# Splitting the first graph's T products by term, and shortening the warming in front of them

### What is the reference?

```python
def L0(x, a, kernel):
    t = einsum('bnm,bmf->bnf', a, x)
    out = relu(einsum('bnf,fd->bnd', t, kernel))
    mask = (sum(x != 0, axis=-1, keepdims=True) > 0)
    return out * mask

def L1(x, adj, Wq_w, Wq_b, Wk_w, Wk_b, Wv_w, Wv_b):
    query = x @ Wq_w.T + Wq_b
    keyt  = x @ Wk_w.T + Wk_b
    value = x @ Wv_w.T + Wv_b
    weight = adj * exp(einsum('bqd,bkd->bqk', query, keyt))
    weight = weight / sum(weight, axis=2, keepdims=True)
    return einsum('bqk,bkd->bqd', weight, value)

x = layernorm(x + L0(x, adj, L0_gnn_kernel))
x = layernorm(x + L1(x, adj, ...))
```

### Which lines change?

In `make_first_t` the six products of a block are ordered by term, not by chunk. The first term (x_h by adj_h) waits for x_h and adj_h alone, the second (x_h by adj_l) for adj_l besides, and the third (x_l by adj_h) for x_l besides. The wait for x_h in front of four warming products is gone with them, and of the two behind the wait for adj_h one is left. `add_to_t` gets the list of terms as an argument; for the other graphs it does what it did.

```diff
-            def add_to_t(f, k):
+            def add_to_t(f, k, terms=range(3)):
                 cols = slice(f * P, (f + 1) * P)
-                for n, (st, mv) in enumerate(passes(x_h, x_l, adj_h, adj_l)):
+                for n in terms:
+                    st, mv = passes(x_h, x_l, adj_h, adj_l)[n]
                     last = nc.tensor.matmul(psum[:, T_BANK[f], :], st[:, k, cols], mv[:, k, :],
                                             start=(k == 0 and n == 0), stop=(k == BLOCKS - 1 and n == 2))
                 return last
 
             def make_first_t():
+
                 for k in range(BLOCKS):
                     pe.wait_ge(x0h_out, k + 1)
-                    pe.wait_ge(x0l_out, k + 1)
                     pe.wait_ge(adjh_out, k + 1)
+                    for f in range(CHUNKS):
+                        add_to_t(f, k, (0,))
                     pe.wait_ge(adj0l_out, k + 1)
                     for f in range(CHUNKS):
-                        last = add_to_t(f, k)
+                        add_to_t(f, k, (1,))
+                    pe.wait_ge(x0l_out, k + 1)
+                    for f in range(CHUNKS):
+                        last = add_to_t(f, k, (2,))
                         if k == BLOCKS - 1:
                             last.then_inc(t_mm, 1)
...
             pe.wait_ge(warm_set, 1)
             keep_warm(19)
-            pe.wait_ge(x0h_out, 1)
-            keep_warm(4)
             pe.wait_ge(adjh_out, 1)
-            keep_warm(2)
+            keep_warm(1)
```

### Where does the old version spend its time?

One profiled execution on the slowest core, in us unless ns is written; L12 is line 12 of the kernel. 1 busy time (PEld: TensorE's weight loads), 2 busy tenths in 40 slices (PEclk: granted clock), 3 DMA queues, 4 the chain that ended last, 5 costly groups with the idle time before them and its releaser, 6 DMA issues.

```text
span 438.0 us, 7499 instructions
## 1 busy us (share of the span) xinstructions
PE 427.0 (97%) x2669; PEld 385.3 (88%) x2669; DVE 347.0 (79%) x919; ACT 280.5 (64%) x565; POOL 193.1 (44%) x159
## 2 busy tenths in 40 slices
PE   7999999999999999999999999999999999999893
PEld 7889899898988989899898989989898898989793
DVE  3778698796969879697896969879696987968785
ACT  5584675767757586675758657576775758656262
POOL 4163454625436363444626435462543636321211
PEclk9999999999999999999999999999999999999998
DMA  7713105023050411406032050602305051100102
GB/s 244 271 50 104 42 1 190 4 71 122 2 192 1 147 47 50 143 0 194 1 97 96 12 182 1 189 5 65 130 0 193 1 138 56 48 1 1 50 0 96
DMA packets 15732, 35.47 MB, mean 81 GB/s; under 512 B 1744, under 2 KB 3024, under 8 KB 15696
## 3 DMA queue, kind: packets, MB, share of 16 engines
q1 hardware_dynamic: 15120, 34.48, 24.0%
q10 hardware_dynamic: 576, 0.52, 0.4%
HBM read 26.61 MB, written 8.39 MB: 80 GB/s over the span
## 4 chain that ended last, share of the span: by engine, by line
PE 94%; DVE 2%; DMA 1%; issue 1%; ACT 1%; DVEq 0%; POOLq 0%; POOL 0%
PE psum L310 20%; PE psum L303 20%; PE psum L370 20%; PE psum L289 10%; PE psum L354 10%; PE psum L261 6%; PE psum L381 3%; PE psum L265 3%; DMA adj<-in_adj_t 1%; DVE u L596 1%; PE psum L242 0%; DVE r L693 0%; DVE x1t_l L743 0%; PE psum L388 0%; DVE stats L699 0%
## 5 line engine op out<-in xcount | busy, mean ns | idle before, releaser
L772 POOL TENSOR_TENSOR adj_l<-adj,adj_h 128x512 fp32r<-128x512 f32 x56 | 72.1, 1299 | 117.5 <-ACT adj_h L464 117.5
L370 PE MATMUL psum<-v_h,wgt_h 128*128 128x258 f32 x256 | 72.4, 283 | 0.0
L370 PE MATMUL psum<-v_l,wgt_h 128*128 128x258 f32 x256 | 72.3, 282 | 0.0
L370 PE MATMUL psum<-v_h,wgt_l 128*128 128x258 f32 x256 | 72.2, 282 | 0.0
L543 ACT ACTIVATE wgt<-psum,c_key 128x512 f32<-128x512 f32 x64 | 43.7, 683 | 24.2 <-PE psum L303 24.2
L583 DVE TENSOR_TENSOR t_l<-psum,t_h 128x512 fp32r<-128x512 f32 x32 | 22.0, 691 | 46.8 <-ACT t_h L468 46.8
L802 POOL TENSOR_TENSOR x1b<-x,bv 128x1024 f32<-128x1024 f32 x16 | 38.2, 2387 | 45.0 <-DVE u L596 43.8
L310 PE MATMUL psum<-adj_h,x_h 128*128 128x512 f32 x128 | 51.2, 400 | 0.1
L537 ACT ACTIVATE wgt_h<-wgt 128x512 fp32r<-128x512 f32 x64 | 40.2, 628 | 16.2 <-DVE wgt L684 16.2
L310 PE MATMUL psum<-adj_h,x_l 128*128 128x512 f32 x128 | 50.0, 391 | 0.0
L303 PE MATMUL psum<-x1t_l,y_h 128*128 128x512 f32 x128 | 50.0, 391 | 0.0
(11 more groups left out here) (89 smaller groups left out, 1133.7 us busy)
## 6 DMA issues: line engine op xcount, KB each, us to landing
adj<-in_adj_t SPq DMA_DIRECT2D x64, 256.0 KB, 5.6
xin<-in_x SPq DMA_DIRECT2D x15, 512.0 KB, 6.4
out<-yout SPq DMA_DIRECT2D x15, 512.0 KB, 3.0
xin<-in_x ACTq DMA_DIRECT2D x4, 128.0 KB, 5.8
wq_f<-in_wq_bq SPq DMA_DIRECT2D x1, 258.0 KB, 5.3
w_f<-in_w SPq DMA_DIRECT2D x1, 256.0 KB, 3.8
wk_f<-in_wk SPq DMA_DIRECT2D x1, 256.0 KB, 4.2
wv_f<-in_wv_t SPq DMA_DIRECT2D x1, 256.0 KB, 5.8
```

Of the source, the lines that this page charges most:

```text
L370: last = nc.tensor.matmul(psum[:, Q_BANK[q], 0:VCOLS], st[:, k, q * P:(q + 1) * P], mv[:, k, :], start=(k == 0 and n == 0), stop=(k == BLO ...
L772: nc.gpsimd.tensor_tensor(adj_l[:, k, :], adj[:, m % RING, k, :], as32(adj_h[:, k, :]), ALU.subtract).then_inc(adjl_out, 1)
```

### How long did it take before?

| what | value |
|---|---|
| median of 3 runs | 441.44 us (439.69 to 442.19) |
| the profiled execution's own time | 439.98 us |
| its span | 438.0 us |
| PE busy | 427.0 us (97%) |
| DVE busy | 347.0 us (79%) |
| ACT busy | 280.5 us (64%) |
| GpSimd busy | 193.1 us (44%) |
| share of PE in the chain that ended last | 94% |
| mean granted TensorE clock | 0.997 |

### What was predicted before the run?

PE was taken to wait for T's first operands, and later to bound the kernel for 15 graphs. About 0.5 us saved once, from the 441.44 us median of three executions, gave 440.9 us, range 439.3 to 442.2 us.

### Did it help?

About level: a run takes 0.27% less time than it did.

The changed kernel takes 438.99 us (median of 15 executions, 438.75 to 439.33), the kernel before 439.97 us (median of 15, 439.51 to 442.19). The ratio is 0.9973, with a 95% interval of 0.9963 to 0.9983: faster by 0.75 to 1.6 us. The two medians are 0.98 us apart. The first three executions of before, whose median stands ahead of the prediction, were 441.44, 439.69 and 442.19 us; two of them lie in the upper tail of the fifteen.

What follows compares the result with a forecast made beforehand.

Steps and rivals of the forecast that it cites:

- T would end 1.0 us earlier: First graph's T on PE: four products run beside the wait for x_l, last of 24 starts near 11.9 us, 1.0 us earlier.
- Later blocks' x_l: T's later blocks: x_l, one every 1.1 us, the last at 10.97 us, comes ahead of its use.
- Only 0.5 us would reach what follows: Behind T: chunk 0's eviction to t_h starts only about 0.55 us earlier, so about 0.5 us is saved once.
- The time of 440.9 us: Whole kernel: 440.9 us, range 439.3 to 442.2 us; within 0.5%: 89%, faster by over 0.5%: 7%.
- Nothing is given back later: After T: PE and VectorE nearly full, then PE bound for 15 graphs, so the shift should last to the end.
- The other side: T's start: with less warming, first eight products at 0.45 us cost 1.8 us, about 442.7 us; slower by over 0.5%: 4%.

### Why was the prediction right in its main mechanism and wrong in its size and range?

**The main cause.** The kernel before held TensorE back until GpSimd had the first block's x_l, although only two of six products of a block need it, and covered the wait with warming products that themselves waited for x_h. The change runs the four products of the block that need no x_l in that wait, and in the trace it does the same for the second block. T of the first graph ends 1.0 us earlier in the traces, 0.6 to 0.8 us reaches the end, and the kernel goes from 439.97 to 438.99 us. What shows it: with PE waiting for the first x_l ahead of T, and the rest of the change in place, the kernel took 439.88 us against 439.73 us before, so the gain was gone; with the longer warming put back it took 440.06 us against 439.82 us, and with the old order and the shorter warming 441.10 us against 439.82 us. Neither half shows a gain alone. Behind the longer warming T started only 0.15 us ahead of x_l, so little of the wait was left to fill; and the shorter warming needs the real products in its place. One trace with the longer warming had T's last product at the same time as the changed kernel (near 11.96 us), with an x_h 0.27 us earlier, so a small gain of the order alone in some executions is not excluded.

**T would end 1.0 us earlier: right in the traces, with some luck.** It was argued that four products fit in front of the first x_l and that the last of 24 would start near 11.9 us. It started near 11.93 us. Later blocks' x_l was said to come ahead of its use. That step missed for block 1 in this execution: its data landed late, and its x_l came just as PE was ready for it (near 8.8 us). The first block had come 0.4 us earlier than in the trace of before, which made up for it; that the two meet at 1.0 us is chance. The end of T in the changed kernel is steady all the same: in its two traces, and in a third of the same kernel with only the last block of T taken chunk by chunk, the last product starts at 11.93, 11.84 and 11.89 us, with x_h starting at 5.71, 5.79 and 5.95 us. Of the kernel before there is one trace, with a late x_h (6.11 us); with the arrival of the changed kernel's trace its T would by an estimate have ended some 0.2 us earlier, so that the change itself is worth 0.7 to 0.8 us at T's end there.

**Only 0.5 us would reach what follows: this is the step that failed, as it followed the first eviction and not the second.** The prediction took the start of the first eviction of T, 0.55 us earlier, as what all the rest hangs on. It started 0.57 us earlier. But O, and the split of the next x, wait for the end of the second eviction, and that was bound before by chunk 1's last product, which came a full 1.0 us earlier. Now the two evictions run back to back in 1.08 instead of 1.28 us and end 0.77 us earlier; the split of the next x began 0.76 us and O 0.65 us earlier, and the 0.76 us came down VectorE's chain to the first product of graph 0's y. At 340 us the shift was still 0.77 us. With the last block of T taken chunk by chunk in the changed kernel, the pair of evictions ended 0.28 us earlier than without that, and y came 0.29 us earlier. In the median span over all executions the whole saving is 0.6 us (437.8 to 437.2 us), so the term should have been 0.6 to 0.8 us.

**The time of 440.9 us, with a range from 439.3 us: missed, mostly by its base.** The sum was taken from 441.44 us, the median of three executions. The median of fifteen is 439.97 us; the profiled execution, at 439.98 us, already stood nearer to that. From 439.97 us the same saving would have given 439.5 us, still 0.5 us over the measured 438.99 us. The rest is the term above, and 0.2 to 0.4 us that the span does not show: the medians of the time differ by 0.98 us in the first comparison and by 0.79 us when it was repeated, those of the span by 0.6 us. In all 27 executions of the changed kernel the time is 1.76 to 1.87 us above the span; of 52 executions of before 25 lie higher, at 1.91 to 3.12 us. Why the kernels differ there is not shown. Before has a longer tail besides: spans of 438.8 us or more stand in 7 of 52 executions of before (439.0 to 439.5 us) and in 1 of 27 of the changed kernel. The mean clock of these seven is 0.997 or more, so a fall to the half clock in mid-kernel is not shown as their cause. A late rise at the start would not be seen in it, since the record reads 1.00 there whatever the pace. None of the seven was traced, and their cause stays open.

**Nothing is given back later: right.** PE is busy for 155.00 of 155.00 us from 45 to 200 us in both kernels.

**The other side, a TensorE that has lost its pace: did not come, but the danger was real.** The prediction put 1.8 us on it and looked for it at T's start, from too little warming. Of that a little is in the trace: T's first product took 0.49 us to the next one, against 0.31 us in the kernel before, and from there the pace was the full one. The large loss the runs show behind a pause. With the warming cut alone, PE waited 0.66 us for adj_h and, behind one warming product, 0.97 us for x_l, and the granted clock then was 0.50 for some 3.4 us, with products 0.43 instead of 0.23 us apart: 1.6 us lost in that execution, and the kernel took 441.10 us against 439.82 us before, of which the half clock is shown for that one execution only. The changed kernel has no such second pause: PE is busy for 0.75 of the 1.00 us from 5.6 to 6.6 us and for all of the next 0.90 us, and its granted clock is 1.00 from there to the end of T. The real products stand where the warming stood.

### What carries over to other kernels?

Where an engine waits for several operands before a group of operations, look at which operation needs which: put those that need only the early operands first, each behind its own wait, and check that nothing idle in kind, such as warming, stands in front of them. Warming products in front of a wait are not free to drop: what they cover must be covered by real work, and here the two edits showed a gain only together. To size what reaches the end, follow the last of a row of evictions, not the first; and take the base of a forecast from the profiled execution as well as from the median, when three times are 2.5 us apart and the change is worth one.

### What was not expected of the hardware?

The granted clock fell behind two pauses of under 1 us each: 0.66 and 0.97 us with the warming cut alone, 0.95 and 0.93 us with the wait for x_l put ahead, each pair with one warming product between. In the other five traces there is one pause of at most 0.96 us, and no fall: in the kernel before, the 0.96 us were followed by six warming products and T, and the granted clock stayed at 1.00. And the long execution does not come every time: of the kernel with the warming cut alone seven of twelve spans were the ordinary 437.7 to 437.9 us and the others 1.1 to 3 us longer.

The granted clock reads 1.00 also in the first microseconds, where the pace tells otherwise. The windows of the changed kernel (length, PE busy, clock, DMA share, GB/s), and its warming products, min/median/max in ns:

```profile
1.20:2.40 1.20, 1.20 (x5) 1.00 0.25 67
```

```profile
L394 PE MATMUL psum<-warm x20: 415/415/584, 1.2 to 5.9; 128*128 128x256 f32 x20
```

All twenty last 415 ns or more, at a granted clock of 1.00, and the first nineteen start 0.22 us apart, where products of twice the columns later start 0.23 us apart; in the kernel before, whose last six stand behind x_h, the shortest of 25 lasts 279 ns. T's first three products in the changed kernel:

```profile
6.24 0.66 PE L311 MATMUL psum<-adj_h,x_h 128*128 128x512 f32 x1
...
6.73 0.39 PE L311 MATMUL psum<-adj_h,x_h 128*128 128x512 f32 x1
6.96 0.39 PE L311 MATMUL psum<-adj_l,x_h 128*128 128x512 f32 x1
```

The second starts 0.49 us behind the first, against 0.31 us in the kernel before (7.62 and 7.93 us), and the third 0.23 us behind the second. The third is the first that needs adj_l, which is ready at 6.52 us, so no part of this is a wait for adj_l: what is left is a TensorE that comes to its full pace during T's first product, about 0.2 us lost in this execution.

The arrival of the first transfers varies between executions by more than the change is worth: the first split of adj starts at 5.57, 5.17, 5.25, 4.91, 5.00, 5.41 and 5.80 us in the seven traces, all behind the same transfers. A single trace's span of two such kernels says little; the same span of 437.3 us was traced for the changed kernel and for the order by term alone, whose median spans differ by 0.7 us.
